# Splitting maxima and exponentials together in the score stage of a graph network kernel

## What was changed

The maxima of a group and the exponentials computed in the same turn of the loop (those of the preceding group) now lie side by side in one float32 tile `top_exp` (two buffers), and one `Splits.put` over both makes all bf16 parts, in one tile `both16`. It runs right after the maxima, so `exponentials` as a separate step at the end of the turn is gone, with its semaphore `exp_split`; TensorE's `sums_of` waits for `topped` instead. The maxima reduce no longer writes `a.tops`: ScalarE copies them there (`keep_maxima`), and the next maxima wait for the semaphore `kept`. ScalarE runs the exponential twice, once into `a.exps` and once into `top_exp`.

```diff
@@ -2074,21 +2074,24 @@
         z, less = (sb(k, ph, n, [LO, T, HEADS]) for n in ("z", "less"))
         e16 = sb(k, ph, "e16", [LO, 3, H], BF16)
         e_t = sb(k, ph, "e_t", [3 * H, LO], BF16)
-        top16, exp16 = (sb(k, ph, n, [LO, T, 3, HEADS], BF16) for n in ("top16", "exp16"))
+        both16 = sb(k, ph, "both16", [LO, 2, T, 3, HEADS], BF16)
+        top16, exp16 = both16[:, 0], both16[:, 1]
+        top_exp = [sb(k, ph, "top_exp", [LO, 2, T, HEADS]) for _ in range(2)]
         chosen = sb(k, ph, "chosen", [3 * H, H, LO], BF16)
         row_of, row_i = sb(k, ph, "row_of", [3 * H, 1]), sb(k, ph, "row_i", [3 * H, 1], I32)
         own_big = sb(k, ph, "own_big", [LO, HEADS, LO], BF16)
         none_big = sb(k, ph, "none_big", [LO, 512], BF16)
-        splits = Splits(k, ph, [LO, T, HEADS])
+        splits = Splits(k, ph, [LO, T * HEADS])
+        pair_splits = Splits(k, ph, [LO, 2 * T, HEADS])
         turned_p = pb(k, ph, "turned_p", [LO, T, LO], BF16)
         dst_p = pb(k, ph, "dst_p", [LO, T, D_HID])
         spread_p = pb(k, ph, "spread_p", [LO, 4, 4, LO])
         e_p = pb(k, ph, "e_p", [3 * H, 1024], BF16)
         top_p = pb(k, ph, "top_p", [LO, 512])
         names = ("hot", "turned", "copied", "based", "split", "e_turned", "e_copied", "spread", "topped", "top_picked",
-                 "less", "exped", "exp_split", "summed", "multiplied", "own", "seen", "fetched", "prepared", "started", "maxed")
+                 "less", "exped", "kept", "summed", "multiplied", "own", "seen", "fetched", "prepared", "started", "maxed")
         (hot, turned, copied, based, split, e_turned, e_copied, spread, topped, top_picked,
-         lessened, exped, exp_split, summed, multiplied, own, seen, fetched, prepared, started, maxed) = (ph.sem(n) for n in names)
+         lessened, exped, kept, summed, multiplied, own, seen, fetched, prepared, started, maxed) = (ph.sem(n) for n in names)
         gathered = Landings(ph, "gathered", 4)
         loaded, stored = ([ph.sem(f"{n}{b}") for b in range(4)] for n in ("loaded", "stored"))
         indices = Indices(k, ph, k.src_d)
@@ -2098,9 +2101,6 @@
 
         def per_head(x):
             return x[:].rearrange("p t (h f) -> p t h f", h=HEADS)
-
-        def three(x):
-            return lambda n: x[:, :, n, :]
 
         with nc.Block() as block:
             @block.sync
@@ -2137,7 +2137,7 @@
                 dve.tensor_scalar(chosen[:], k.column[0:3 * H, 0:H].unsqueeze(2).broadcast_to([3 * H, H, LO]),
                                   row_of[:], None, ALU.is_equal).then_inc(prepared, 1)
 
-                for to in (e[2], e[3], top16, exp16, hot_d[6], hot_d[7]):
+                for to in (e[2], e[3], both16, hot_d[6], hot_d[7]):
                     dve.memset(to[:], 0.0)
                 c.after(dve.memset(turned16[3][:], 0.0))
                 dve.sem_inc(prepared, 1)
@@ -2161,24 +2161,26 @@
                     c.after(dve.tensor_tensor(less[:], e[(b + 2) % 4][:], less[:], ALU.subtract))
                     dve.tensor_scalar(z[:], less[:], 0.0, None, ALU.min).then_inc(lessened, 1)
 
-                def maxima(g):
+                def maxima(g, b):
 
                     dve.wait_ge(spread, g + 1)
-                    top = a.tops[:, tiles(g), :]
-                    dve.tensor_reduce(top.rearrange("p t h -> p (t h)"),
+                    dve.wait_ge(kept, g)
+                    dve.sem_inc(seen, 1)
+                    dve.tensor_reduce(top_exp[b % 2][:, 0].rearrange("p t h -> p (t h)"),
                                       spread_p[:].rearrange("p a b l -> p (a b) l"), AX.X, ALU.max).then_inc(maxed, 1)
-                    dve.wait_ge(maxed, g + 1)
-                    splits.put(dve, c, top, three(top16)).then_inc(topped, 1)
+
+                def parts(g, b, maximum=True):
+                    if maximum:
+                        dve.wait_ge(maxed, g + 1)
+                        dve.sem_inc(seen, 1)
+                    dve.wait_ge(exped, g + 1)
+                    pair_splits.put(dve, c, top_exp[b % 2][:].rearrange("p n t h -> p (n t) h"),
+                                    lambda n: both16[:].rearrange("p a t s h -> p (a t) s h")[:, :, n, :]).then_inc(topped, 1)
 
                 def products(g, i, b):
                     dve.wait_ge(loaded[b % 4], i * 32 + (b // 4 + 1) * 16)
                     c.after(dve.tensor_tensor(prod[b % 4][:], prod[b % 4][:], got[b % 4][:], ALU.mult))
                     dve.tensor_reduce(a.most[:, tiles(g), :], per_head(prod[b % 4]), AX.X, ALU.max).then_inc(multiplied, 1)
-
-                def exponentials(g):
-
-                    dve.wait_ge(exped, g + 1)
-                    splits.put(dve, c, a.exps[:, tiles(g), :], three(exp16)).then_inc(exp_split, 1)
 
                 with dve.Fori(0, G // 8) as i:
                     c.again()
@@ -2189,14 +2191,14 @@
 
                         one_hot(dve, hot_d[(b + 2) % 8][:], column16[:], k.lo_d[:, tiles(g + 2)]).then_inc(hot, 1)
                         below_maxima(g, b)
-                        maxima(g)
+                        maxima(g, b)
+                        parts(g, b)
                         products(g, i, b)
-                        exponentials(g)
                 below_maxima(G, G)
-                maxima(G)
-                exponentials(G)
+                maxima(G, G)
+                parts(G, G)
                 below_maxima(G + 1, G + 1)
-                exponentials(G + 1)
+                parts(G + 1, G + 1, False)
                 dve.wait_ge(summed, G + 3)
                 dve.tensor_reduce(a.sums[:, tiles(G + 2), :], sum_of.rearrange("p t s h -> p t h s"), AX.X, ALU.add)
 
@@ -2234,7 +2236,7 @@
 
             def sums_of(pe, g, b):
 
-                pe.wait_ge(exp_split, g + 1)
+                pe.wait_ge(topped, g + 1)
                 for t in range(T):
                     m = nc.tensor.matmul(top_p[:, 64 + 6 * t:70 + 6 * t], hot_d[(b + 6) % 8][:, :, t],
                                          exp16[:, t].rearrange("p s h -> p (s h)"), start=True, stop=True)
@@ -2283,13 +2285,20 @@
                 nc.scalar.copy(turned16[b][:], turned_p[:]).then_inc(copied, 1)
                 nc.scalar.copy(turned_s[:], turned_p[:]).then_inc(copied, 1)
 
-            def exps_of(act, g):
+            def exps_of(act, g, b):
 
                 act.wait_ge(lessened, g + 1)
-                nc.scalar.activation(a.exps[:, tiles(g), :], z[:], ACT.Exp).then_inc(exped, 1)
+                nc.scalar.activation(a.exps[:, tiles(g), :], z[:], ACT.Exp)
+                nc.scalar.activation(top_exp[b % 2][:, 1], z[:], ACT.Exp).then_inc(exped, 1)
+
+            def keep_maxima(act, g, b):
+                act.wait_ge(maxed, g + 1)
+                act.sem_inc(seen, 1)
+                nc.scalar.copy(a.tops[:, tiles(g), :], top_exp[b % 2][:, 0]).then_inc(kept, 1)
 
             @block.scalar
             def _(act):
+                act.sem_inc(kept, 1)
                 for g in range(2):
                     act.wait_ge(turned, g + 1)
                     nc.scalar.copy(turned16[g][:], turned_p[:]).then_inc(copied, 1)
@@ -2299,15 +2308,17 @@
                         g = i * 4 + b
                         act.wait_ge(e_turned, g + 1)
                         nc.scalar.copy(e_t[:], e_p[:, 0:LO]).then_inc(e_copied, 1)
-                        exps_of(act, g)
+                        exps_of(act, g, b)
 
                         copies(act, (b + 2) % 4, g + 2, i * 32 + 32 if b >= 2 else i * 32)
+                        keep_maxima(act, g, b)
                         act.wait_ge(multiplied, g + 1)
                         act.sem_inc(seen, 1)
                         act.dma_start(group(a.prods, g), prod[b][:]).then_inc(stored[b], 16)
                         act.dma_start(group(a.turned, g), turned16[b][:]).then_inc(stored[b], 16)
-                exps_of(act, G)
-                exps_of(act, G + 1)
+                exps_of(act, G, G)
+                keep_maxima(act, G, G)
+                exps_of(act, G + 1, G + 1)
                 for b in range(4):
                     act.wait_ge(stored[b], QUADS * 32)
```

## The program it belongs to

```python
# attention layer (one of four graph layers): 100,000 edges, 2 heads of 32
en = feat_src[src]
ev = feat_dst[dst]
e = jax.nn.leaky_relu(en + ev, negative_slope=NEG_SLOPE)
e = jnp.sum(e * attn, axis=-1, keepdims=True)
m = jax.ops.segment_max(e, dst, num_segments=n)
m = jnp.where(jnp.isfinite(m), m, 0.0)
ee = jnp.exp(e - m[dst])
denom = jax.ops.segment_sum(ee, dst, num_segments=n)
alpha = ee / jnp.maximum(denom[dst], 1e-09)
msg = jax.nn.softmax(en * r_feat * alpha, axis=-1)
g_agg = jax.ops.segment_sum(msg, dst, num_segments=n)
```

## The kernel as it stood

| what | value |
|---|---|
| time, median of 3 | 9770.9 us (9770.19 to 9772.17) |
| profiled execution | 9768.9 us, span 9767.0 us |
| VectorE busy over the span | 6433.9 us (66%) |
| ScalarE busy over the span | 3324.4 us (34%) |
| TensorE matmul busy over the span | 5654.0 us (58%) |
| GpSimd busy over the span | 5686.1 us (58%) |
| first to last maxima reduce (start to start) | 3937.6 to 5151.8 us |

### One profiled run, no edit

One profiled execution on the slowest core, in us unless ns is written; L12 is line 12 of the kernel. 1 busy time (PEld: TensorE's weight loads), 2 busy tenths in 40 slices (PEclk: granted clock), 3 DMA queues, 4 the chain that ended last, 5 costly groups with the idle time before them and its releaser, 6 DMA issues. The chain is left out here.

```text
span 9767.0 us, 138424 instructions
## 1 busy us (share of the span) xinstructions
PE 5654.0 (58%) x33282; PEld 4585.9 (47%) x33411; DVE 6433.9 (66%) x16744; ACT 3324.4 (34%) x7350; POOL 5686.1 (58%) x5785
## 2 busy tenths in 40 slices
PE   5333255555777776777774666666545555763333
PEld 3111154444655553666664666666434444433333
DVE  7555577774422222898897888888567777656666
ACT  0000033332144441222224777777442222332221
POOL 2777577773077773766663555555147766037776
PEclk8565555555577885666665555555565555875555
DMA  7332222222577773333346999999332222798887
GB/s 214 135 135 82 69 75 75 76 75 91 175 276 266 271 277 63 92 90 89 90 87 230 351 355 351 353 353 354 117 115 53 51 50 50 285 325 262 262 262 224
DMA packets 894561, 1760.01 MB, mean 180 GB/s; under 512 B 486978, under 2 KB 487287, under 8 KB 889896
## 3 DMA queue, kind: packets, MB, share of 16 engines
q0 software_dynamic: 317952, 1023.05, 32.3%
q1 hardware_dynamic: 537384, 598.27, 18.3%
q10 hardware_dynamic: 39168, 138.04, 3.6%
HBM read 1150.36 MB, written 611.50 MB: 180 GB/s over the span
## 5 line engine op out<-in xcount | busy, mean ns | idle before, releaser
L1706 POOL DMA_INDIRECT got<-corners,now x1664 | 1688.6, 1015 | 1519.5 <-DVE now L1696 645.7
L1706 POOL DMA_INDIRECT got<-node_rows,now x1664 | 1612.4, 969 | 1050.7 <-DVE now L1691 508.8
L1706 POOL DMA_INDIRECT got<-patches,now x832 | 796.3, 957 | 607.4 <-DVE now L1696 358.5
L2477 PE MATMUL sum_p<-msg_s,hot_s 128*128 128x64 f32 x3328 | 734.1, 422 | 509.1 <-DVE msg_s L1952 509.1
L902 POOL DMA_INDIRECT d_rows<-row x832 | 833.5, 1002 | 302.0 <-issue 244.1
L2477 PEld LDWEIGHTS sum_p<-msg_s,hot_s 128*128 128x128 f32 x3328 | 717.6, 332 | 515.1 <-issue 515.1
L659 POOL DMA_INDIRECT s_rows<-row_now,pos_i x784 | 754.2, 962 | 270.7 <-issue 201.6
L2033 PE MATMUL acc_p<-msg,hot_s 128*128 128x32 f32 x1664 | 376.2, 402 | 681.9 <-DVE msg L1960 681.9
L1749 DVE TENSOR_TENSOR a<-a,sum_p 128x64 f32 x832 | 184.0, 221 | 773.8 <-issue 408.2
L2033 PEld LDWEIGHTS acc_p<-msg,hot_s 128*128 128x128 f32 x1664 | 362.7, 330 | 696.2 <-issue 696.2
L1646 ACT COPY z<-made_p 128x384 f32<-128x384 f32 x1225 | 500.4, 505 | 539.2 <-PE made_p L1622 475.5
(11 more groups left out here) (424 smaller groups left out, 13468.6 us busy)
## 6 DMA issues: line engine op xcount, KB each, us to landing
corners<-z SPq DMA_DIRECT2D x245, 960.0 KB
corners<-z SPq DMA_DIRECT2D x98, 864.0 KB
d_rows<-empty ACTq DMA_DIRECT2D x32, 1586.0 KB
row<-d_rows SPq DMA_DIRECT2D x104, 488.0 KB
corners<-z SPq DMA_DIRECT2D x49, 672.0 KB
s_rows<-empty ACTq DMA_DIRECT2D x32, 962.0 KB
row<-s_rows SPq DMA_DIRECT2D x104, 296.0 KB
got<-node_rows,now POOLq DMA_INDIRECT x1664, 2.4
```

The costliest lines, as they stand in the source:

```text
L1706: pool.indirect_dma_start(out=to[b][:, t, :], out_offset=None, in_=table, in_offset=bass.IndirectOffsetOnAxis(ap=indices.now[b][:, t:t + 1 ...
L2477: m = nc.tensor.matmul(sum_p[b2][:, t, :], hot_s[b2][:, t, :], msg_s[b2][:, n, t, :], start=n == 0, stop=n == 1)
```

## On the chip

The edit saved 1.3% of the run time.

The changed kernel took 9642.41 us (median of 6 runs, 9639.17 to 9643.69) against 9770.55 us (median of 6, 9768.42 to 9772.17): a ratio of 0.9868, 95% interval 0.9855 to 0.9881, or 128 us less. The prediction was 9677 us with a range of 9650 to 9705. The profiled execution took 9640.46 us with a span of 9638.7 us.

What follows compares the result with a forecast made beforehand. VectorE was taken to bound the kernel where the change acts. A saving of 1.19 us less three costs of 0.1 us gave 0.9 us a group, times 104 = 94 us, hence 9677 us, range 9650 to 9705.

Steps and rivals of the forecast that it cites:

- the right path: Score stage: VectorE sets the pace, so the 0.9 us saved in each of 104 groups, 94 us, all counts.
- ScalarE's second exponential and copy of the maxima: ScalarE: second exponential adds 0.25 us, done about 4501.2, before the merged split at 4502.77; the copy has a whole group's time.
- TensorE keeps up: Sums' matmuls end 2.1 us before VectorE reads them in the next group; the change uses up 0.9 us of that.
- GpSimd's floor: GpSimd's gathers allow at least 9.6 us a group, under the new 10.7; could cap the gain, not undo it.
- the sum of the gain of one group: VectorE's net saving in each score-stage group, 0.9 us, times 104 groups = 94 us.
- the removed split, five steps: VectorE, end of each group: the exponentials' own split, 1.19 us from 4505.26 to 4506.45, is saved.
- the common split, twice the elements: VectorE's remaining split, 32 instead of 16 elements per partition: 0.02 us more a step, 0.1 us in all.
- two added increments, with their waits: VectorE: two semaphore increments, before the maxima and before the parts, cost about 0.1 us a group.
- the end of the group: VectorE: the tail of the products' reduce, overlapped by the exponentials' cast before, may show again, costing 0.1 us.
- The forecast's rival: Merged split comes 1.2 us a group late, TensorE's next maxima slip: about 9785 us; no chance of its own stated.

## Review

### Why the prediction was right in kind and too small in size

**The main cause.** The kernel is 128 us faster because VectorE, which is busy for 90% of the score stage and hardly ever waits in it, no longer runs a chain of five short dependent instructions in each of the 104 groups. With everything else of the change kept and only the one split made two again, the kernel took 9755.03 us against 9766.26 us for the kernel before in the same series: 117 of the 128 us came back. The forecast said so, and named the right path.

**What held.** That ScalarE's second exponential and copy of the maxima cost nothing: both exponentials were done 2.1 us before they were needed. That TensorE keeps up: VectorE waited 2.2 us in all for its sums in the 1065 us of the stage that were looked at. That GpSimd would not take the gain away: with its gathers taken out of the changed kernel a group only went from 10.447 to 10.355 us. This one held by a hair. The forecast put GpSimd's floor at 9.6 us a group, by taking one wait of 2.01 us for every group's; over the stage GpSimd waited 138.7 us for the index copies, 1.3 us a group, and in the changed kernel, where that wait is down to 2.4 us, its eight gathers take 10.37 us of the 10.447. That doubling the elements of a short step from 16 to 32 costs almost nothing: 0.055 us for the whole split without gathers (0.1 us had been allowed).

**The step that failed is the sum of the gain of one group**: 0.9 us forecast, 1.26 us by the traces. Its terms, measured in the two kernels without gathers, where nothing disturbs the steps:

```
us a group                                   forecast   measured
the removed split, five steps                  -1.19     -1.118
the common split, twice the elements           +0.1      +0.055
two added increments, with their waits         +0.1      +0.163
the end of the group                           +0.1      -0.144
other                                            -       +0.03
sum without gathers                              -       -1.01
fewer casts held by gathers                      -       -0.25
sum                                            -0.9      -1.26
```

- *The end of the group had the wrong sign.* The forecast added 0.1 us because, with the exponentials' cast gone, the tail of the products' reduce (0.69 us) might show again. But the index copy simply took the cast's place under that tail. Before, it stood behind a short cast that had nothing to cover it, and the next group's first operation followed 0.246 us after it. Now that distance is 0.112 us, and 0.101 us without gathers. With the split merely moved away from the end of the group, the kernel before already took 9745.85 us, 18 us less. This is 0.24 us a group of the 0.36 missed.
- *The casts held beside the gathers were not in the sum*: the forecast put them at nothing. The removed split was sized from one group, as 1.19 us; its mean over 102 groups was 1.260 us and without gathers it is 1.118 us. The difference is casts that take longer at a fixed distance behind the start of a gather. With GpSimd's gathers replaced by plain transfers from SyncE the kernel before took 9728.23 us and the changed one 9623.65 us, 105 us apart instead of 128, so some 23 of the 128 us are held operations that no longer cost time (0.34 us a group before, 0.09 in the changed kernel). A mean of 320 ns for one cast beside 176 ns for its neighbours of the same size was in the profile before, and I read past it. The Trainium skill, page "SBUF — State Buffer", section "SBUF: two separate sides", says that VectorE and GpSimd share a port pair as an exclusive lock, which VectorE takes in a two-port performance mode, as for a float32 copy within SBUF, and that GpSimd cannot write the descriptors of its transfers meanwhile. This case's traces agree in that the operations held by more than 0.1 us were short ones with one input (casts, the index copy, the minimum with zero), at 0.51 to 0.71 us after a gather's start, while none of some 150 subtractions at the same distances was held. They show the other direction, VectorE held and not GpSimd; that it is the port that the operations wait for, no run here shows.
- *The increments cost more than allowed*, 0.163 instead of 0.1 us: 0.110 us behind the maxima reduce and 0.053 us before it. At both places a wait was added along with the increment, and no run parts the two.

The errors in the split (1.19 against 1.118), the width and the increments come to 0.09 us and partly cancel what the other two add. The forecast's rival, that the time would go up to about 9785 us, because the common split comes too late for TensorE, left no sign in the changed kernel's trace: the common split started 2.1 us after both exponentials were done.

The Trainium skill, page "VectorE: DVE Perf Modes", section "Rules for kernel authors", says of chained operations to "Minimize op *count*, not sems". The first half agrees with the 0.21 us a step on 16 elements and 0.22 to 0.23 us on 32. The second half does not quite: the added increments with their waits cost 0.163 us a group here.

### What to carry to other kernels

Where an engine is bound by chains of short dependent instructions, lay two independent operands side by side and run the chain once; price it by start-to-start distances averaged over all groups, not by one group. Look at what stands behind the removed piece: the index copy cost 0.10 us in the shadow of a 0.69 us reduce and 0.246 us behind another short instruction. Look at the second busiest engine as well, with its waits summed over the stage: here GpSimd had 1.3 us a group to spare before and 0.08 us afterwards. Where instructions of one shape have two durations in the profile, find what they collide with before summing, and ask whether the next instruction waits for them: here the held ones cost 0.34 us a group in one order and 0.09 us in the other.

### What the runs showed of the hardware

- A VectorE cast of 128x16 elements that starts 0.5 to 0.7 us after the start of a GpSimd gather takes up to 0.43 us instead of 0.17 us. Without gathers all of them took 0.17 to 0.18 us. The subtractions of the same size kept a mean of 0.175 to 0.183 us.
- The changed kernel lost less time to this than the kernel before, because fewer operations were held (108 by more than 0.1 us instead of 247) and 101 of the 108 (the last cast of the scores and `z`, the minimum with zero) stand where the next instruction does not wait for them. Which ones are held depends on how the gathers, 1.25 us apart, fall on VectorE's order, so I would not forecast their size from the order alone.
- A semaphore increment added on VectorE together with a wait cost 0.05 us in front of the maxima reduce and 0.11 us behind it, a quarter to a half of a 0.21 us step; which of the two costs it was not measured apart.
